# Two conditioned transformer layers: paired products of the last 17 rows, earlier first norms, one pool of PSUM banks

### What is the reference?

```python
mod = silu(c) @ Wa + ba                       # shift, scale, gate for attention and for the MLP
x = x + g_msa[:, None] * _attn(_modulate(_ln(x), sh_msa, sc_msa), Wq, Wk, Wv, Wp, bp)   # causal, over tokens
x = x + g_mlp[:, None] * (silu(h @ W1 + b1) @ W2 + b2)        # h = _modulate(_ln(x), sh_mlp, sc_mlp)
# second layer
qkv = h @ qkv_w + qkv_b
attn = softmax(einsum('nthd,ntkd->nthk', q * scale, k))       # heads against heads of one token
x = x + gate_msa[:, None] * (einsum('nthk,ntkd->nthd', attn, v) @ proj_w + proj_b)
x = x + gate_mlp[:, None] * (gelu(h @ fc1_w + fc1_b) @ fc2_w + fc2_b)
```

### What was edited?

- The last 17 rows of a product are contracted over 32 rows instead of 128. The weights are packed so that one half of the output columns has them on rows 0 to 31 and the other half on rows 64 to 95; the two products of a pair go to different banks. This holds for queries and keys, both hidden layers and the second layer's QKV, which is now two halves of 216 columns. Values and the first projection contract 32 rows, unpaired.
- The transposed last rows of a norm are put on all four groups of 32 rows, by four products with the identity in place of one transposition.
- The first norm has a buffer for each tile (statistics, variance, root, rows), and its centred rows stay in SBUF in place of a PSUM bank. The first norms of tiles 3 to 7 come early in VectorE's list.
- PSUM banks come from one array, by a table for each stage and tile. With it, all four engines' lists are in a new order.
- The clearing of the two blocks of last rows by VectorE (`zeros0`, `zeros1`) is gone, and each is loaded by two transfers.

```diff
+HOME = {
+    "V": (5, 2, 3, 0, 4, 4, 0, 5),
+    "qk": ((4, 1), (6, 4), (3, 4), (3, 2), (4, 2), (5, 6), (5, 0), (4, 2)),
...
+COPIES = {"st0": TILES, "mv0": TILES, "ve0": TILES, "rstd0": TILES, "xm0": TILES}
...
-        bank_a = pb("bank_a")
...
+        banks = ctx.enter_context(nc.psum_tensor("banks", [P, 7, 512], F32))
+        psum = [banks[:, i, :] for i in range(7)]
...
-            nc.vector.memset(rest0[:], 0.0).then_inc(S["zeros0"], 1)
...
+            def rest_in_groups(ps, held):
+
+                for at in range(0, P, REST):
+                    last = mm(ps[at:at + REST, P:2 * P], held[:, P:XW], ident[:], start=True, stop=True)
+                return last
...
-                for k in range(KC):
-                    last = nc.tensor.transpose(ps[:, k * P:(k + 1) * P], xm[i][:, k * P:(k + 1) * P], ident[:])
+                nc.tensor.transpose(ps[:, 0:P], held[:, 0:P], ident[:])
+                last = rest_in_groups(ps, held)
...
             def queries_keys(t):
...
+                for j in range(2):
+                    cols = slice(j * P, (j + 1) * P)
+                    for which in range(2):
+                        mm(to[which][0:HI + GW, cols], wqk[:, which, j, :], x[:, 0, :], start=True, stop=False)
+                    for which, at in enumerate((LO, HI)):
+                        last = mm(to[which][0:HI + GW, cols], rqk[which][:, j, :], x[at:at + REST, 1, :],
+                                  start=False, stop=True)
...
             def hidden(t, i):
...
-                for m in range(MC):
-                    cols = P if m < MC - 1 else ML
-                    dst = big[:, m * P:(m + 1) * P] if m < MC - 1 else small[0:ML, 0:P]
-                    for k in range(KC):
-                        last = mm(dst, w1[i][k][:, m * P:m * P + cols], xmT[xi][:, k, :],
-                                  start=k == 0, stop=k == KC - 1)
+                for at, m in ((0, 0), (P, 1)):
+                    for r in range(2):
+                        mm(to[r][:, at:at + P], w1m[i][:, (2 * r + m) * P:(2 * r + m + 1) * P], x[:, 0, :], start=True, stop=False)
+                    for r, row in enumerate((LO, HI)):
+                        mm(to[r][:, at:at + P], rup[i][row:row + REST, at:at + P], x[row:row + REST, 1, :], start=False, stop=True)
+                mm(to[0][0:ML, 2 * P:3 * P], w1m[i][:, 4 * P:MLP], x[:, 0, :], start=True, stop=False)
+                last = mm(to[0][0:ML, 2 * P:3 * P], rup[i][0:REST, 2 * P:UW], x[0:REST, 1, :], start=False, stop=True)
...
             def qkv1(t):
...
+                for r in range(2):
+                    mm(to[r][:, 0:QW], x[:, 0, :], wqkvm[:, r * QW:(r + 1) * QW], start=True, stop=False)
+                for r, at in enumerate((LO, HI)):
+                    last = mm(to[r][:, 0:QW], x[at:at + REST, 1, :], rqkv[r], start=False, stop=True)
```

VectorE's list between the residual of tile 0 and the gate of tile 1:

```diff
+            statistics(6, 0)
+            variance(6, 0)
+            statistics(7, 0)
             centre(3, 0)
-            dve.wait_ge(S["pe_xT0"], 3)
             modulate(3, 0)
+            variance(7, 0)
+            centre(4, 0)
+            dve.wait_ge(S["cen0"], 5)
+            centre(5, 0)
+            variance_eps(6, 0)
+            dve.wait_ge(S["cen0"], 6)
+            centre(6, 0)
+            modulate(4, 0)
             gate(0, 1)
+            causal_sum_inverse(1)
             residual(0, 1)
...
             gate(1, 0)
```

More of the change, by code:

```diff
@@ L69, in behind, with halves, hidden_halves @@
         return out
+    def halves(lo, hi):
+        out = np.zeros((2, REST, max(lo.shape[1], hi.shape[1])), np.float32)
+        out[0, :, 0:lo.shape[1]] = lo
+        out[1, :, 0:hi.shape[1]] = hi
+        return out.reshape(2 * REST, -1)
+    def hidden_halves(m, bias):
+        r = behind(m, bias)
+        return halves(np.concatenate([r[:, 0:2 * P], r[:, 4 * P:MLP]], axis=1), r[:, 2 * P:4 * P])
+    nothing = np.zeros((REST, 0), np.float32)
     wq, wk = spread(w["L0_cond_Wq"]), spread(w["L0_cond_Wk"])
@@ L106, in sb, with copies, of @@
             return ctx.enter_context(nc.sbuf_tensor(name, shape, dt))
+        def copies(name, shape):
+            return [sb(f"{name}_{k}", shape) for k in range(COPIES.get(name, 1))]
+        def of(held, t):
+            return held[t % len(held)]
         def pb(name):
@@ L300, in _ @@
             sp.dma_start(wqkvm[:], src["qkv1"]).then_inc(load["qkv1"], 16)
-            sp.wait_ge(S["zeros1"], 1)
-            sp.dma_start(rest1[0:REST], src["rest1"]).then_inc(load["rest1"], 16)
+            for half, at in enumerate((LO, HI)):
+                sp.dma_start(rest1[at:at + REST], src["rest1"][REST * half:REST * half + REST]).then_inc(load["rest1"], 16)
             keep(sp, 1)
@@ L328, in _ @@
             for i in LN:
[L329 to L332, removed]
+                for ap in xm[i]:
+                    nc.gpsimd.memset(ap[:, D:D + 1], 1.0)
+                    nc.gpsimd.memset(ap[:, 1 + D:XW], 0.0)
+            for ap in ctx0:
+                nc.gpsimd.memset(ap[:, D:D + 1], 1.0)
+                last = nc.gpsimd.memset(ap[:, 1 + D:KC * P], 0.0)
+            last.then_inc(S["borders"], 1)
             pool.wait_ge(S["cleared"], 2)
@@ L627, in _ @@
-            copy_probs(6)
+            copy_queries(7)
+            spread_keys(7)
+            copy_context(6)
+            exp_heads(4)
+            copy_norm(5, 2)
+            copy_qkv(5)
+            exp_causal(7)
+            copy_probs(7)
+            copy_norm(6, 1)
+            silu_hidden(6)
             copy_norm(2, 3)
-            copy_queries(7)
-            exp_heads(4)
+            copy_context(7)
+            exp_heads(5)
             gelu_hidden(2)
-            spread_values(7)
@@ L836, in _ @@
             centre(0, 1)
-            statistics(3, 0)
             centre(2, 0)
@@ L890, in _ @@
             variance(1, 2)
-            statistics(6, 0)
+            causal_max(3)
             variance_eps(1, 2)
             centre(1, 2)
+            dve.wait_ge(S["act_p"], 3)
+            causal_shift(3)
+            modulate(1, 2)
+            value_products(0, 1)
+            causal_sum_inverse(2)
+            causal_context(2)
             value_products(0, 0)
-            modulate(1, 2)
+            sum_values(0, 3)
+            sum_values(0, 0)
+            sum_values(0, 1)
             gate(2, 0)
+            heads_sum(0)
@@ L921, in _ @@
+            residual(3, 0)
+            sum_scores(1, 2)
+            statistics(3, 1)
+            causal_max(4)
+            variance(3, 1)
+            sum_scores(1, 3)
+            variance_eps(3, 1)
+            causal_shift(4)
+            heads_max(1, 3)
+            centre(3, 1)
+            heads_shift(1)
+            modulate(3, 1)
             features_to_rows(0)
-            sum_scores(1, 0)
             gate(2, 1)
-            causal_sum_inverse(3)
             residual(2, 1)
-            causal_context(3)
@@ L969, in _ @@
-            sum_scores(2, 1)
-            gate(3, 1)
-            causal_sum_inverse(4)
-            residual(3, 1)
-            causal_context(4)
-            heads_max(2, 1)
-            statistics(3, 2)
+            gate(3, 1)
+            features_to_rows(1)
+            residual(3, 1)
+            sum_scores(2, 1)
+            statistics(3, 2)
+            sum_scores(2, 3)
+            variance(3, 2)
+            heads_max(2, 3)
+            variance_eps(3, 2)
             heads_shift(2)
-            variance(3, 2)
@@ L978, in _ @@
-            variance_eps(3, 2)
+            modulate(0, 3)
+            centre(3, 2)
+            gate(4, 0)
             gate(1, 2)
-            centre(3, 2)
+            modulate(3, 2)
+            residual(4, 0)
             residual(1, 2)
-            modulate(3, 2)
-            statistics(1, 3)
-            gate(4, 0)
+            statistics(4, 1)
+            value_products(2, 0)
+            variance(4, 1)
+            heads_sum(2)
+            causal_sum_inverse(5)
+            statistics(1, 3)
@@ L985, in _ @@
+            centre(4, 1)
+            variance_eps(4, 1)
+            causal_context(5)
+            modulate(7, 0)
+            sum_values(2, 1)
+            modulate(4, 1)
+            sum_values(2, 2)
+            sum_values(2, 0)
+            sum_values(2, 3)
             variance(1, 3)
-            residual(4, 0)
+            heads_sum_inverse(2)
+            centre(1, 3)
             variance_eps(1, 3)
-            statistics(4, 1)
-            variance(7, 0)
-            variance(4, 1)
-            centre(1, 3)
@@ L1009, in _ @@
-            heads_context(2, 0)
-            sum_scores(3, 0)
-            heads_to_rows(2)
-            sum_scores(3, 3)
-            features_to_rows(2)
+            heads_context(2, 3)
+            sum_scores(3, 3)
+            heads_to_rows(2)
+            gate(0, 3)
+            sum_scores(3, 0)
+            gate(5, 0)
+            features_to_rows(2)
+            residual(5, 0)
+            modulate(1, 3)
             sum_scores(3, 1)
             gate(4, 1)
```

(228 more changed lines are left out.)

927 lines of the change are left out of this document (379 added, 548 removed), and 14 rows, old and new, of tables (HOME, S).

### Where does the old version spend its time?

How to read it: one execution, slowest core, us unless ns; L and a number is a source line. 1 busy time by engine, 2 the same in 40 slices (tenths; PEclk the granted TensorE clock), 3 DMA queues, 4 the chain that set the end, 5 groups by cost and what they waited for, 6 DMA issues and landing times.

```text
span 183.7 us, 5525 instructions
## 1 busy us (share of the span) xinstructions
PE 164.2 (89%) x2233; PEld 122.8 (67%) x2233; DVE 144.2 (78%) x409; ACT 98.5 (54%) x205; POOL 102.7 (56%) x155
## 2 busy tenths in 40 slices
PE   7999989589888997999999898999897998969993
PEld 2565548557876775887689688779775863635782
DVE  6514491349889999999999999999899999999411
ACT  3155548248967845884685476854715822600420
POOL 4310021118175949956994995979399579481100
PEclk9999999969999999999999999999999999999999
DMA  5981360599999500000000000000000000000000
GB/s 147 237 264 24 88 187 20 166 252 310 223 225 220 104 4 0 5 4 0 20 0 4 0 20 0 5 17 5 0 4 16 4 0 16 2 0 18 2 16 16
DMA packets 8475, 12.14 MB, mean 66 GB/s; under 512 B 1538, under 2 KB 7170, under 8 KB 8450
## 3 DMA queue, kind: packets, MB, share of 16 engines
q1 hardware_dynamic: 8196, 11.73, 25.1%
q10 hardware_dynamic: 254, 0.07, 0.2%
HBM read 10.98 MB, written 0.81 MB: 64 GB/s over the span
## 4 chain that ended last, share of the span: by engine, by line
PE 53%; DVE 18%; ACT 9%; POOL 5%; issue 4%; SPq 4%; DMA 4%; ACTq 0%; DVEq 0%
PE bank_b L1357 9%; PE bank_f L1357 6%; PE bank_e L1368 4%; PE bank_a L1289 4%; POOL pa L250 4%; SPq L264 4%; PE bank_f L1389 4%; DVE bank_d L792 3%; DMA MOD<-kept 2%; ACT Kx L505 2%; PE bank_f L1368 2%; PE bank_c L1357 2%; PE bank_c L1342 2%; DVE xm L721 2%; PE bank_f L1223 2%
## 5 line engine op out<-in xcount | busy, mean ns | idle before, releaser
L356 POOL TENSOR_TENSOR rstd<-ve,mhalf 128x1 f32<-128x1 f32 x32 | 19.0, 596 | 55.2 <-DVE ve L705 55.0
L250 POOL TENSOR_TENSOR pa<-P,QKV 128x288 f32<-128x288 f32 x44 | 39.0, 910 | 11.8 <-ACT P L535 11.8
L242 POOL TENSOR_TENSOR pq<-QKV 128x288 f32<-128x288 f32 x56 | 42.4, 794 | 2.9 <-ACT QKV L531 2.9
L769 DVE TENSOR_REDUCE s<-pq 128x64 f32<-128x576 f32 x32 | 23.0, 733 | 0.7 <-POOL pq L242 0.4
L792 DVE TENSOR_REDUCE bank_d<-pa 128x36 f32<-128x576 f32 x32 | 23.0, 742 | 0.0
L714 DVE SCALAR_TENSOR_TENSOR bank_d<-X,mv,MOD 128x144 f32<-128x144 f32 x32 | 13.5, 423 | 5.8 <-DMA MOD<-kept 3.3
L1357 PE MATMUL bank_b<-xmT,w1m 128*128 128x128 f32 x72 | 14.6, 284 | 0.9 <-ACT xmT L480 0.9
L505 ACT ACTIVATE Kx<-bank_a,kmask 100x256 f32<-100x256 f32 x32 | 12.5, 481 | 3.5 <-PE bank_a L1289 3.5
L1357 PE MATMUL bank_b<-xmT,rest 128*128 128x128 f32 x72 | 13.9, 275 | 0.0
L721 DVE SCALAR_TENSOR_TENSOR xm<-bank_d,rstd,MOD 128x144 f32<-128x144 f32 x32 | 11.3, 359 | 2.5 <-POOL rstd L356 2.0
L1289 PE MATMUL bank_a<-xmT,attn 128*100 128x128 f32 x64 | 12.6, 278 | 0.3 <-ACT xmT L480 0.3
(11 more groups left out here) (142 smaller groups left out, 389.2 us busy)
## 6 DMA issues: line engine op xcount, KB each, us to landing
MOD<-kept SPq DMA_DIRECT2D x16, 216.0 KB, 6.2
MOD<-kept SPq DMA_DIRECT2D x16, 108.0 KB, 4.0
MOD<-kept SPq DMA_DIRECT2D x24, 54.0 KB, 3.8
wa<-in_wa SPq DMA_DIRECT2D x4, 270.0 KB, 5.3
w<-in_dn SPq DMA_DIRECT2D x2, 360.0 KB, 6.1
w1m<-in_up SPq DMA_DIRECT2D x2, 288.0 KB, 5.7
out<-X SPq DMA_DIRECT2D x8, 72.0 KB, 1.6
X<-in_x SPq DMA_DIRECT2D x1, 432.0 KB, 6.7
```

The costliest lines, as they stand in the source:

```text
L242: return engine.tensor_tensor(pq[:, hs], q.unsqueeze(2).broadcast_to([P, n, H, HD]), k.unsqueeze(1).broadcast_to([P, n, H, HD]), ALU.mult)
L250: return engine.tensor_tensor(pa[:, hs], p.unsqueeze(2).broadcast_to([P, n, HD, H]), v.unsqueeze(1).broadcast_to([P, n, HD, H]), ALU.mult)
L356: nc.gpsimd.tensor_tensor(rstd[i][:], ve[i][:], mhalf[:], ALU.pow).then_inc(S[f"rstd{i}"], 1)
L769: nc.vector.tensor_reduce(s1[:, hs], pq[:, hs], axis=AX.X, op=ALU.add).then_inc(S[f"s1_{piece}"], 1)
```

### How long did it take before?

| | |
|---|---|
| median of 3 runs | 187.28 us (185.22 to 188.32) |
| profiled execution, own time | 185.49 us |
| its span | 183.7 us, granted clock 0.991 |
| TensorE busy | 164.2 us, 89% |
| VectorE busy | 144.2 us, 78% |
| ScalarE busy | 98.5 us, 54% |
| GpSimd busy | 102.7 us, 56% |
| the chain that ended last | TensorE 53%, VectorE 18%, ScalarE 9%, GpSimd 5% |

### What was predicted before the run?

VectorE's work between 50 and 165 us was taken as the floor, with TensorE nearly full beside it. Early norms 4, VectorE idle time 2 and tail 1 sum to 7 us, from 187.3 to 180.0 us, range 175.5 to 185.5.

### Did it help?

New time over old: 1.1765, so slower.

The change made the kernel slower by 17.6%: 219.65 us median (218.08 to 221.51, 4 runs) against 187.67 us of before in the same runs, ratio 1.1765 with a 95% interval of 1.1573 to 1.1957. The forecast was 180.0 us, in a range of 175.5 to 185.5.

What follows compares the result with a forecast made beforehand.

Steps and rivals of the forecast that it cites:

- Pairing the 17-row products: TensorE, 16 hidden layers and 8 query and key stages: two products fewer each, 12 us less if row groups run side by side.
- The QKV in halves: TensorE, second layer's QKV: halves save a quarter of 1.45 us, eight times, 2.9 us less.
- A transposition costs 0.14 us more: TensorE, norms: the second half as four identity products costs about one product of 0.25 against 0.11, 32 times, 4.5 us more.
- VectorE's work in the full stretch sets the floor: Between 50 and 165 us both engines are nearly full, so TensorE's saving of about 10 us cannot be collected whole.
- The 7 us: Whole kernel: 4 us from early first norms, 2 from VectorE's idle time, 1 from the tail after the last head work.
- The strongest way to the other side: Late modulation rows of tiles 4 to 7 stop VectorE; transposing products do not overlap, 10 us more on TensorE: 189 us.
- the gain of the early norms: VectorE: first norms of tiles 5 to 7 and part of 4 move ahead of 50 us, about 4 us off.
- The direction: Whole kernel: slower was given 0.07, within 2% 0.21, faster by over 2% 0.72.

### Why was the prediction wrong?

The main cause of the slower kernel is the new forms of the products: TensorE loses 0.13 to 0.20 us at each change between 128-row and 32-row products, and it runs at half clock for long stretches. With the old products put back into the new order, banks and norms, the kernel took 189.40 us instead of 219.65: 30.25 of the 32 us. With the new products kept and only the 128-row ones of a stage put first, the kernel took 204.45 us. What the 30 us are, by estimate from the windows of the two traces (TensorE's busy time in each 25 us, times the granted clock there, summed; what is lost is busy time less that sum):

| TensorE, us | before | after | old products, new order |
|---|---|---|---|
| work at full clock | 162.6 | 176.7 | 157.0 |
| lost to half clock | 1.7 | 24.7 | 5.0 |
| idle | 19.5 | 16.4 | 25.1 |
| span | 183.7 | 217.8 | 187.1 |

From the last column to the one before it: 20 us more work, 20 us more of half clock, 9 us less idle time. The split is rough: a hidden layer of after took 2.84 us at full clock and 4.99 at half, less than twice, so the sum puts somewhat too little to work and too much to half clock. The column of the kernel before includes 57 filler products, the other two 38, a difference of some 4 us of work.

- **Pairing the 17-row products takes two products off each hidden layer and each queries-and-keys stage, 48 x 0.25 = 12 us.** This is the step that failed. The pairs do run side by side: with all 128-row products of a stage first, two pairs took 0.64 us with one change of form in it. But the sum priced products by their count and took the change between 128 and 32 rows as free. It costs 0.20 us each way where the two alternate, read from steps of 0.42 us against 0.22 between like products. A hidden layer with six such changes took 2.84 us, where it took 2.56 before and 2.06 was forecast; with two changes it took 2.34. Queries and keys went from 1.83 to 2.01 us. In place of 12 us less these stages cost about 6 us more (16 x 0.28 and 8 x 0.18). The QKV in halves, forecast at 2.9 us less, gained nothing (1.49 us against 1.45). Values, which was not in the sum because it has no pairs, went from 0.70 to 1.60 us with eight changes, 7 us over eight tiles.
- **A transposition costs 0.14 us more, 4.5 us in all.** The mechanism was named, the size was off: about 0.31 us more, 32 times, 10 us. The four identity products have 32 output columns each and are another form as well; what part of the 0.31 us is changes of form was not separated.
- **The clock was not in the sum at all.** It was 0.991 before, and nothing was said of it. After, it was 0.875, and from 85 to 95 us TensorE was busy for all 10 us at a clock of 0.50. Contracting the second products over 32 rows in the kernel before, and nothing else, took the clock to 0.777 and the time from 187.31 to 275.72 us. With one transposition in place of the four identity products TensorE had some 9 us less work and the kernel still took 223.38 us, since half clock cost 11 us more. So the clock went down with the new forms and came back, to 0.962, when they were taken out. That it falls because the array stands still during the changes is argued and not shown.
- **VectorE's work in the full stretch sets the floor, and it gives 7 us.** Right of the kernel before, and without force after: from 75 to 100 us VectorE worked 12.70 of 25 us. The limit was taken from the old profile and kept although the change touched the engine beside it, which was as full. The 7 us did not come without the new forms either: with the old products in the new order the kernel took 189.40 us against 187.31.
- **The strongest way to the other side: VectorE stands before the centring of tile 4, and the four identity products cost 10 us; then 189 us.** Both came true, the second at its price: VectorE waited 8.91 us at that place, and the identity products took about 10 us more of TensorE. The 30 us above 189 us are the changes in the other stages and the clock, which neither way had. The wait's own price is small: the kernel with the old products in the new order has it too, 8.87 us, and was 2.1% slower than before (1.1 to 3.2%), with the later first modulation (copied at 26.93 us instead of 15.45) and the gain of the early norms in the same figure. Moving the modulation earlier, with the new products, gave 4 us between the medians; these parts were not separated further.

The direction was given a chance of 0.07. What made that too small was one untested assumption that carried the largest term. The small products that it was drawn from, 32 score products in 0.60 us, are all of one form. But the trace before did show a price where the form changes: the first product of a hidden layer took 0.32 us behind score products (106.62 to 106.94), and 0.22 behind a transposition of 128 rows and 128 columns (124.14 to 124.36).

### What carries over to other kernels?

Count the changes of form on TensorE, not only the products: here a change between alternating 128-row and 32-row products cost 0.20 us, about as much as a whole 128x128 float32 product (0.22 us). A short contraction pays only where the short products stand together and in parallel groups; with few rows left over, zero-padded rows in the form of their neighbours were the cheaper way, by 30 us in this kernel. And when TensorE is nearly full, price a change at both clock levels: the same hidden layer took 2.84 us at one and 4.99 at the other, and work taken off TensorE came back as half clock.

### What did the runs show of the hardware that was not expected?

- Alternating 128-row and 32-row products start 0.42 us apart, products of one form 0.22 us apart, with the same 128 columns moved in both.
- TensorE ran at half clock while it was busy without a gap (all 10 us from 85 to 95 us at a clock of 0.50; 24.86 of 25 us at a mean of 0.64). Steps of 0.42 us stand in the record without idle time between them, so the time of a change counts as busy, and a full busy share did not mean a full clock here.
- Some 9 us less work on TensorE (one transposition for four identity products) left the time no lower, 223.38 against 219.65 us, with the clock at 0.828 against 0.875.
- The recorded clock did not fit one execution: in one of four of a kernel with grouped rows and single transpositions, 1.00 stood on record while the kernel took 284.53 us against 192.44 to 199.67, and eight 128-row instructions took 2.15 us where they took 1.05 in another kernel with the same hidden layer.
